# Layer 1 attention: a group's preparation in eight phases instead of four, one PSUM bank each for projections and turned tiles, and bf16 zeros in the gated FFN

**Trace summary.** The page is one execution under the profiler, slowest core; times in us unless marked ns, Lnnn a source line. Parts: engine busy times, 40 slices in busy tenths (PEclk is TensorE's granted clock), DMA queues, the critical chain, the costliest instruction groups (busy, mean ns, idle before and its releaser), DMA issues. The chain is left out here.

```text
span 3141.6 us, 40049 instructions
## 1 busy us (share of the span) xinstructions
PE 2401.7 (76%) x11600; PEld 1850.7 (59%) x11600; DVE 1742.7 (55%) x4172; ACT 1240.2 (39%) x3558; POOL 929.7 (30%) x1053
## 2 busy tenths in 40 slices
PE   3699999987477887788877897355996126999787
PEld 2577766654256666666666675254885015777665
DVE  3677742234277777777777423554333377777333
ACT  1355543320344543454544312155574104555321
POOL 0366620034123322333233000062003403555234
PEclk7899999987689999999999988577998558999888
DMA  4300013332100000000000010061253200000343
GB/s 196 154 27 27 27 59 93 93 95 86 72 1 1 1 1 1 1 1 1 1 1 1 30 41 24 2 251 37 89 161 120 65 0 28 10 2 1 128 152 117
DMA packets 95439, 172.36 MB, mean 55 GB/s; under 512 B 17874, under 2 KB 73134, under 8 KB 93624
## 3 DMA queue, kind: packets, MB, share of 16 engines
q1 hardware_dynamic: 76856, 126.47, 11.9%
q0 software_dynamic: 18432, 44.05, 4.4%
HBM read 111.76 MB, written 65.01 MB: 56 GB/s over the span
## 5 line engine op out<-in xcount | busy, mean ns | idle before, releaser
L1222 POOL TENSOR_TENSOR a_s<-a_s,a_rinv 128x128 f32<-128x128 f32 (+1 forms) x512 | 243.4, 505 | 256.5 <-DVE a_rinv L1398 252.2
L1349 ACT ACTIVATE a_s<-a_s,a_nmax 128x128 f32<-128x128 f32 (+1 forms) x512 | 227.7, 446 | 179.1 <-DVE a_nmax L1392 174.3
L1790 POOL TENSOR_TENSOR a_rcos<-a_qk,a_cos 128x1280 f32<-128x1280 f32 x32 | 92.6, 2895 | 667.2 <-ACT a_qk L1967 667.2
L851 POOL DMA_INDIRECT f_yg<-y,l_slot x128 | 126.3, 987 | 406.7 <-issue 364.8
L211 POOL DMA_INDIRECT xg<-all_xn,l_slot_d x192 | 194.3, 1012 | 39.3 <-issue 39.3
L2063 DVE SCALAR_TENSOR_TENSOR a_s<-a_pS,all_cmask 128x384 f32<-128x384 f32 x128 | 70.9, 554 | 214.1 <-PE a_pS L1874 214.1
L605 DVE TENSOR_TENSOR e_hid<-e_gate,e_pG 128x128 f32<-128x128 f32 (+1 forms) x192 | 59.4, 309 | 234.2 <-ACT e_gate L580 234.2
L1288 PE MATMUL a_pv<-a_pT,a_v 128*128 128x256 f32 x512 | 161.0, 396 | 18.0 <-ACT a_pT L1359 18.0
L1392 DVE TENSOR_REDUCE a_nmax<-a_s 128x1 f32<-128x128 f32 (+1 forms) x512 | 156.7, 348 | 8.8
L1268 PE MATMUL a_ring<-a_kT,a_qT 128*128 128x256 f32 x512 | 160.3, 396 | 0.0
L1863 PE MATMUL a_pq<-all_ident,a_src 128*128 128x128 f32 x640 | 111.5, 316 | 55.2 <-DVE a_tt L2090 42.5
(11 more groups left out here) (290 smaller groups left out, 6666.2 us busy)
## 6 DMA issues: line engine op xcount, KB each, us to landing
e_xs<-xg SPq DMA_DIRECT2D x176, 128.0 KB, 2.2
y<-e_ys SPq DMA_DIRECT2D x176, 128.0 KB, 1.7
l_wres<-in_L_resident SPq DMA_DIRECT2D x3, 4224.0 KB
xg<-blank_zeros SPq DMA_DIRECT2D x4, 3072.0 KB
s_w<-in_L_bank SPq DMA_DIRECT2D x32, 384.0 KB, 4.0
l0e_wres<-in_L_resident SPq DMA_DIRECT2D x4, 2432.0 KB
f_w<-in_L_bank SPq DMA_DIRECT2D x16, 448.0 KB, 3.2
f_w<-in_L_shared SPq DMA_DIRECT2D x14, 448.0 KB, 3.5
```

The costliest lines, as they stand in the source:

```text
L851: nc.gpsimd.indirect_dma_start(out=yg[i % GR][:, :], out_offset=None, in_=y, in_offset=bass.IndirectOffsetOnAxis(ap=slot[:, t, j:j + 1], a ...
L1222: last = nc.gpsimd.tensor_tensor(rows, rows, rinv[:, h, t:t + 1].broadcast_to([P, hi - lo]), ALU.mult)
L1349: last = nc.scalar.activation(s[:, h % SLOTS, lo:hi], s[:, h % SLOTS, lo:hi], ACT.Exp, bias=nmax[:, h % SLOTS, t:t + 1], accum_out=rsum[:, ...
```

**Timings so far.**

| what | value |
|---|---|
| median of 3 runs | 3144.28 us (3141.09 to 3149.79) |
| the profiled execution's own time | 3143.49 us |
| its span in the trace | 3141.6 us |
| mean granted clock of PE | 0.869 of full speed |
| busy over the span | PE 76%, DVE 55%, ACT 39%, POOL 30% |
| layer 1 attention, first head's scores to last output | 852.8 to 1756 us |
| instructions | 40049 |

**Reference program.**

```python
q = hidden_states @ Wq; k = hidden_states @ Wk; v = hidden_states @ Wv; g = k   # k, v, g repeated 4x over heads
qs = softmax(q, axis=-1); ks = softmax(k, axis=-1); gl = log_sigmoid(g) / 16
sq = _apply_rotary(q, cos, sin); sk = _apply_rotary(k, cos, sin)
def step(S, inp):                       # o_gla: decayed linear attention over qs, ks, v
    S = S * exp(g_t)[..., None] + k_t[..., None] * v_t[..., None, :]
    return S, einsum('bhk,bhkv->bhv', q_t, S)
attn = softmax(where(causal, einsum('bqhd,bkhd->bhqk', sq, sk) * D**-0.5, min), axis=-1)
o = 0.5 * einsum('bhqk,bkhd->bqhd', attn, v) + 0.5 * o_gla
return o.reshape(b, n, H * D) @ Wo
```

**Modification.** The preparation has eight phases instead of four, and the lead is 10 slots instead of 6, so that two groups are in preparation at any time, four phases apart: phases 0 and 4 share a slot, and so on.

- phase 0: projection of query tile 0, copied at once, with the key head; phase 1: projection of tile 1, copied. The rotation on POOL starts when both are there (`q_read`).
- phase 1: DVE's shift of tile 0; phase 2: shift of tile 1 (640 wide each), and the projection and copy of the values.
- phase 3: exponential and sums; phase 4: the multiplication by the decays.
- phase 5: lot 0 is turned; phase 6: lots 1 and 2; phase 7: lots 3 and 4.
- All projections use one bank `pq`, all turned lots one bank `pt` (two banks as before, with other uses). A lot is turned only after the lot before it was copied.
- There is a fourth buffer for values. The rotation's add waits for the third lot of the group before instead of its fifth.
- In `gated_ffn` the zeros are bf16 instead of f32.

```diff
-        zero = sp.sb("zero", [1, 512])
+        zero = sp.sb("zero", [1, 512], BF16)
...
-    LEAD = 6
+    LEAD = 10
...
-        pq = [sp.ps(f"pq{i}", [P, 512]) for i in range(2)]
+        pq = sp.ps("pq", [P, 512])
+        pt = sp.ps("pt", [P, 512])
...  POOL
-                    pool.wait_ge(qk_ready, n + 1)
+                    pool.wait_ge(q_read, QT * (n + 1))
...
-                    after(pool, tt_done, NTT * n)
+                    after(pool, tt_done, NTT * (n - 1) + 3 if n else 0)
...  PE: project, turn
-                    after(pe, tt_even_read, 3 * n)
-                    after(pe, tt_odd_read, 2 * n)
+                    after(pe, q_read, QT * n + t)
...
                     if m == 0:
                         pe.wait_ge(rotated, n + 1)
-                        pe.wait_ge(qk_ready, n + 1)
                     if m == 2:
                         pe.wait_ge(decayed, n + 1)
...
+                    if m % 2:
+                        pe.wait_ge(tt_even_read, 3 * n + (m + 1) // 2)
+                    else:
+                        after(pe, tt_even_read if m == 0 else tt_odd_read, 3 * n if m == 0 else 2 * n + m // 2)
...  PE: the order in a slot
+                    at = [group_at(slot, phase) for phase in range(8)]
                     if 0 <= slot + 2 < NH:
                         scores(slot + 2)
-                    if fresh is not None:
-                        project(fresh, 0)
-                    if turning is not None:
-                        turn(turning, 0)
-                        turn(turning, 1)
+                    for phase in range(2):
+                        if at[phase] is not None:
+                            project(at[phase], phase)
+                    if at[6] is not None:
+                        turn(at[6], 1)
+                    if at[7] is not None:
+                        turn(at[7], 3)
                     if 0 <= slot - 2 < NH:
                         output(slot - 2)
-                    if fresh is not None:
-                        project(fresh, 1)
...
                     if 0 <= slot < NH:
                         turn_p(slot)
-                    if fresh is not None:
-                        project_values(fresh)
-                    if turning is not None:
-                        turn(turning, 2)
-                        turn(turning, 3)
+                    if at[2] is not None:
+                        project_values(at[2])
+                    if at[5] is not None:
+                        turn(at[5], 0)
                     if 0 <= slot - 1 < NH:
                         values(slot - 1)
-                    if turning is not None:
-                        turn(turning, 4)
+                    if at[6] is not None:
+                        turn(at[6], 2)
+                    if at[7] is not None:
+                        turn(at[7], 4)
...  DVE: the order in a slot
                     if 0 <= slot + 2 < NH:
                         maxima(slot + 2)
-                    if turning is not None:
-                        copy_turned(turning, 1)
+                    if at[6] is not None:
+                        copy_turned(at[6], 1)
+                    if at[7] is not None:
+                        copy_turned(at[7], 3)
                     if 0 <= slot + 1 < NH:
                         join(slot + 1)
-                    if shifting is not None:
-                        shift(shifting)
-                    if summing is not None:
-                        sums(summing)
-                        decay_qk(summing)
-                    if turning is not None:
-                        copy_turned(turning, 3)
+                    if at[1] is not None:
+                        shift(at[1], 0)
+                    if at[2] is not None:
+                        shift(at[2], 1)
+                    if at[3] is not None:
+                        sums(at[3])
+                    if at[4] is not None:
+                        decay_qk(at[4])
```

More of the change, by code:

```diff
@@ L1698, in attention_mixed @@
         down = [sp.sb(f"down{i}", [P, QT, HKV, EH]) for i in range(2)]
-        v = [sp.sb(f"v{i}", [P, QT, EH]) for i in range(3)]
+        v = [sp.sb(f"v{i}", [P, QT, EH]) for i in range(4)]
         top = sp.sb("top", [P, QT * HB])
@@ L1958, in decay_exps, with gather_qk @@
                     nc.scalar.activation(down[b % 2][:, t, :, :], split(pkd), ACT.Exp, scale=-1.0).then_inc(decay_ready, 1)
-                def gather_qk(n):
+                def gather_qk(n, t):
                     b, gr = divmod(n, HKV)
-                    after(act, rotated, n)
-                    after(act, sub_ready, n)
-                    nc.scalar.activation(qk[:, :, GQ, :], keys[b % 2][:, :, gr, :], ACT.Copy)
-                    for t in range(QT):
-                        act.wait_ge(q_done, n * QT + (t + 1))
-                        last = nc.scalar.activation(qk[:, t, 0:GQ, :], split(pq[t]), ACT.Copy)
-                    last.then_inc(qk_ready, 1)
+                    if t == 0:
+                        after(act, rotated, n)
+                        after(act, sub_ready, QT * n)
+                        nc.scalar.activation(qk[:, :, GQ, :], keys[b % 2][:, :, gr, :], ACT.Copy)
+                    act.wait_ge(q_done, n * QT + (t + 1))
+                    nc.scalar.activation(qk[:, t, 0:GQ, :], split(pq), ACT.Copy).then_inc(q_read, 1)
                 def softmax_exps(n):
-                    act.wait_ge(sub_ready, n + 1)
+                    act.wait_ge(sub_ready, QT * (n + 1))
                     nc.scalar.activation(e[:, :, :, :], e[:, :, :, :], ACT.Exp).then_inc(e_ready, 1)
@@ L1975, in copy_values @@
                     act.wait_ge(v_done, n + 1)
-                    after(act, oT_done, GQ * (n - 2))
-                    nc.scalar.activation(v[n % 3][:, :, :], pv, ACT.Copy).then_inc(v_ready, 1)
+                    after(act, oT_done, GQ * (n - 3))
+                    nc.scalar.activation(v[n % 4][:, :, :], pv, ACT.Copy).then_inc(v_ready, 1)
                 def copy_turned(n, m):
@@ L2002, in _ @@
                 for slot in SLOTS_ALL:
-                    fresh, summing, turning = group_at(slot, 0), group_at(slot, 2), group_at(slot, 3)
+                    at = [group_at(slot, phase) for phase in range(8)]
                     if 0 <= slot + 1 < NH:
                         exps(slot + 1)
-                    if summing is not None:
-                        softmax_exps(summing)
-                    if fresh is not None:
-                        gather_qk(fresh)
-                    if turning is not None:
-                        copy_turned(turning, 0)
+                    if at[3] is not None:
+                        softmax_exps(at[3])
+                    for phase in range(2):
+                        if at[phase] is not None:
+                            gather_qk(at[phase], phase)
                     for phase in range(4):
```

52 lines of the change are left out of this document (24 added, 28 removed).

**Predicted.** No engine was full: PE and DVE lost time waiting for each other in uneven slots. Period 27.8 to 24.5 us over 31 periods gives 103, less 8 and 9, plus 45: 131 off 3144.3, so 3013 us, range 2940 to 3090.

**Effect.** The edit saved 4.1% of the run time.

The changed kernel takes 3017.97 us, the median of 4 runs (3013.21 to 3020.01), beside 3145.66 for the kernel before: a ratio of 0.9592, interval [0.9574, 0.961], or 4.1% faster. The forecast was 3013, range 2940 to 3090. The profiled execution took 3017.78 us, 125.7 less than that of before.

| stretch | before | after | gained | forecast |
|---|---|---|---|---|
| first projection of a batch's keys to the first scores | 37.9 | 46.9 | -9.0 | -9 |
| first scores to the last output projection | 903.0 | 817.7 | 85.3 | 95 |
| three FFNs, first zero to last | | | 15.0 + 17.4 + 15.9 = 48.3 | 45 |
| all the rest | | | 1.1 | 0 |

The account below looks back on a forecast made before the run.

Parts of the forecast that it names:

- DVE sets the period: Attention stage: DVE's 18.7 us of work plus 5.8 of waits for POOL make 24.5 a group, above PE's 20.1.
- Waits for POOL: Attention group: DVE's two-SBUF-input instructions wait for POOL's rotation, 2.3 + 0.6 + 2.9 = 5.8 us; bounds nothing and 9.0.
- The first meeting: Slot {1,5}: DVE's half subtraction meets POOL's 2.90 us multiply and waits about 2.3 us.
- One bank each: no cost: Projections and turned tiles, one PSUM bank each: other PE work hides the copies, so no time is lost.
- Rival 3: Slower: DVE's odd tile copies behind its maxima hold PE's fill and the scores; period 29.7 us, 3174 in all; chance 0.06.
- PE waiting more for joins than for tile copies: Expected sign in the attention stage: PE's waits for DVE's joins exceed those for its tile copies; no size given.
- rival 2: Single banks bind: seven fills a group each wait for a copy, 20.1 + 6.5 = 26.6 us; 3079 in all; chance 0.19.
- PE's 20.1: PE's work per attention group, summed from earlier rows: 12.6 + 3.4 + 1.1 + 3.0 = 20.1 us.
- rival 1: POOL's rotation misses DVE's two-input work, so PE sets a period of 21.5 us; 2921 in all; chance 0.15.
- Batch groups, +1.2 each: Seven batch groups: ACT's table work shares a slot with a query copy, adding 1.2 us each to the 2.8; -8 us.
- Start, -9: First rotated tile to first scores: 14 us instead of 5.1, from the longer lead; -9 us, bounds -4 and -14.
- FFN zeros, 45: FFN: bf16 zeros take one pass per matmul, 49 us in six halves; 45 taken, bounds 31 and 54.

Follow-up runs that it names:

- the groups of 23.11: Short plain groups in the run of the changed kernel with f32 zeros as before (attention part alone); that run took 3065.6 us, 0.9733 of the kernel before.
- the bias: Changed kernel with the maximum's subtraction moved from DVE into ScalarE's exponential as its bias, ten instructions instead of one; 2926.43 us, 0.9289 of the kernel before.

**Why the prediction was right, point by point.**

**DVE sets the period: right but for 1.6 us of a group, in which it waits for PE.** Forecast 18.7 of its own and 5.8 behind GpSimd, 24.5; measured 18.8 and 4.4, and 1.6 of idle, 24.8. That the totals lie 0.3 apart is luck: the 1.4 too many for GpSimd stand in for the idle time. Taking the waits for GpSimd away gave 20.1; taking PE's late copy away alone gave 23.55. Of the signs named, DVE stayed at 92% of a group, not above 95, and its longest wait for scores in the stage is 4.3 us.

**"Waits for POOL", 5.8: the mechanism right, the size 1.4 too high.** The first meeting was placed rightly (2.3 forecast and measured; "near 3 us" for the half subtraction, 3.15). The other two were not. The half multiplies were to cost a join 0.6; it loses 0.2. The add was to slip in between that join's two instructions and cost 2.9. It started at 1252.90, when the second of them was already running (the pair ends at 1253.06), and so met the next two-input instruction, the second subtraction, for 1.9. No join is near 3.5; the longest in this group is 0.98.

**"One bank each: no cost": the step that failed.** It costs 1.25 us a group: 24.80 against 23.55 with a second bank or an earlier copy, 36 to 37 us of the stage (26 to 43 between the medians). The step looked at PE's order alone, found 1.85 us of other work ahead of the lot, and took the copy to be 0.7 us long. It did not ask where the copy stands on DVE, nor what the wait for it does to PE's clock. By the groups of 23.11 above, which have the same wait at a clock of 1.00, the wait by itself is covered, as the step had it; the 1.6 us of DVE's idle time come with the low clock behind it. Rival 3 asked the first, and named the place exactly (copy behind maxima, fill behind copy, scores behind fill). It priced it at 5.2 us on top of everything, where the measured price is 1.25. "PE waiting more for joins than for tile copies" was wrong for the same reason: 61.2 us for copies.

The Trainium skill's rule ("Perfetto Trace Analysis", section Matmuls), to rotate matmul groups through banks, holds for the changed kernel, where a second bank gives 37 us of the stage; so does an earlier copy with the one bank, 36. It is not the 6.5 us a group of rival 2, and with the bias, where DVE has slack, a second bank changes nothing (20.98 both).

**PE's 20.1: 0.7 too high for its clock, 1.4 too low for this kernel.** The rows that it was made from stand at the higher level: the bias's run, at a clock of 1.00, has the same 1.88, 1.03, 1.06 and 0.60. But lots and values went in with their whole spans, 0.60 and 1.06, where the next instruction starts 0.44 and 0.89 behind them. At that level the same 114 instructions take 19.41, and rival 1, that GpSimd misses DVE, would have given 20.1, not 21.5. In the changed kernel part of them run at the lower level and they take 21.50, for which the sum had no term.

**Batch groups, +1.2 each: short by 1.0.** 5.0 us a cycle instead of 4.0, 7 us in seven. One of the four takes 26.8 us whichever of these waits is removed.

**Start, -9: right** to 0.1, and mostly by the steps named. From the end of GpSimd's first add (847.7 before, 830.5 now) to the first scores pass 13.5 us where 14 were forecast, beside 5.1: 8.3 of the 9.0, and the rest lies ahead of it. From 831.47 on it is group 1's second projection and five turns with a wait for most copies, group 1's values among them, 12.5 us:

```profile
831.47 3.78 PE L1833 MATMUL a_pq<-a_wq,all_xT 128*128 128x512 f32 x4 [8.52 <-ACT a_qk L1965]
835.05 1.06 PE L1861 MATMUL a_pt<-all_ident,a_src 128*128 128x128 f32 x4
836.79 1.12 PE L1861 MATMUL a_pt<-all_ident,a_src 128*128 128x128 f32 x4 [0.69 <-ACT a_tt L1978]
...
843.95 0.55 PE L1871 MATMUL a_pS<-a_tt 128*128 128x128 f32 x2 [0.69 <-ACT a_tt L1978]
```

**FFN zeros, 45: 48.** One pass per matmul, as bounded by the products' rows. Nothing is given back to the clock: at the three starts it rises 3.6, 4.4 and 5.4 us behind the first product before, with 7.16 us of zeros ahead, and 4.4, 3.2 and 3.5 after, with 1.86 ahead. The 4 us kept back for that were not needed. A new wait of 1 us for the weights' low parts (products at 2919.27, zeros done at 2918.3) took some of it. The zeros themselves take 0.46 and 0.25 us each, where 0.43 and 0.23 were forecast.

**What to carry to other kernels.**

When a change shares one buffer between steps, look for the emptying instruction in its own engine's order, not only for the work that covers it on the filling engine: what stands ahead of the copy, and what that waits for, is the wait. Here it cost time where PE's clock fell behind it, and an earlier copy or a second bank left enough slack for that. An instruction of GpSimd that reads SBUF is a lock of its length for DVE's two-input work; halving the GpSimd instruction (61 us) or moving the two-input work to ScalarE (91 us) was worth more here than any order of banks and copies (26 to 43 in the medians, 36 to 37 in the stage). And the gains of edits that remove different waits of one loop don't add once the next engine sets the pace: three that paid 26 to 61 us alone paid nothing behind the fourth.

**What the runs showed that I had not expected.**

A wait on PE can cost PE more than its length. In the changed kernel 2.59 us of waiting are followed by 6.16 us, 0.69 of them another wait, at a clock of 0.72, and PE's work of a group is 21.50 instead of 19.41 us; with the bias, where the only wait is 1.57, the clock is 1.00 over 900 to 1500 us. Not every such wait has it: the groups of 23.11 have the same 2.58 and 0.69 and a clock of 1.00, and these runs don't show what decides. Whether the time is lost depends on who sets the period: with the second bank a wait of 2.46 is followed by 0.65 over the next 4.81 us, and PE is busy 21.10 us, but the group takes DVE's 23.56. So PE's busy time is no constant of the work, and a sum made from it at one clock is not the floor at the other.

The exclusion of GpSimd and DVE works by the instruction, not by the column: in halves GpSimd's multiply takes 3.63 us instead of 2.90, since DVE gets in between, and the kernel is 2.0% faster for it (2957.25 / 3017.97).
